# Attention with VectorE's sums one unit ahead of its shift, and a patch embedding that is loaded and spread in another order

## The chip, the cores and the metric

The kernel runs on one core of one Trainium2 chip. The time is the device time of one execution in microseconds (us). PE is TensorE, DVE is VectorE, ACT is ScalarE, POOL is GpSimd and SP is SyncE.

## The reference

One transformer block on 32 images with 16 image tokens and 32 text tokens each, width 256, in float32:

```python
x = _layernorm(_patchify(img, 16), ln1_w); x = x @ W.T          # patch embedding, 768 -> 256
h = concat([_layernorm(x, ln2_w) + sincos_2d, txt], axis=1)     # 48 tokens per image
h = h + attn(_layernorm(h))     # 16 heads of 16, causal; top-64 keys of 48 (late keys repeat the query's own)
h = h + ffn(_layernorm(h))      # shared FF 256-1024-256, plus the best 2 of 8 experts of that size
```

## The kernel before

All 1536 tokens are 12 tiles of 128 rows: in each of 4 rounds of 8 images there is one tile of image tokens and two of text. The program writes one instruction stream for each engine; an engine carries out its stream in order, and semaphores join the streams.

*Start.* For each round, `embed` of PE turns six 128x128 blocks of the patches (`px`) into PSUM, `turned` of DVE copies them to `pn_t`, and PE multiplies by `tw_t` in 12 matmuls. `statistics`, `variance` and `scale_patches` of DVE normalise the patches ahead of that; the inverse root is taken on POOL. DVE's second `embed` normalises the result into `h`. The rounds' text tiles are loaded into `h` directly. SP issues all loads of patches, projection weights (`w_t`) and text; ACT issues the constants, eight pieces of the attention bias (`bias3`) and a store of zeros to `rows` (3.9 MB), which waits for all text.

PE's order at the start is: embeddings 0, 1 and 2, the transposes of round 0's normalised rows (`transpose_xn`), embedding 3, and then round 0's projections, first scores and values.

*Attention.* A round has four units, numbered n = 0 to 15; a unit is four images with half of the heads. PE's loop is, per unit, `transpose_probs(n)`, `scores(n + 2)`, `attend(n)`, and then side work of the unit u of the round: transposes of the next round's rows and the router (u = 0), the next round's projections (u = 1 and 2), the output projection of the round before (u = 1), the next round's values and the transposes for the router (u = 3). DVE's loop is:

```python
n = UNITS * i + u
if n + 1 < UNITS * ROUNDS:
    shift(n + 1)          # add the bias, take maxima, subtract
denominators(n)           # sums of the exponents, reciprocal
...                       # side work: normalise, residual, spread, router
```

ACT takes `exps(n + 1)`, then `put(n)` (the turned probabilities to SBUF), `heads_out(n)` and copies of the side work. POOL multiplies exponents by reciprocals (`multiply(n)`), takes roots, adds the output bias and splits the first shared weights into two parts.

*Behind attention* come the router's ranks, a scatter of rows to the experts by POOL, and 43 tiles of feed-forward work on PE. Weights of up to two experts lie in a ring of two slots; the buffers of the start (`px`, `pn_t`, `tw_t`, `bias3`) share the SBUF of `xs` and `raw`, the landing place of weights, so POOL loads no weights until all embedding is done (`tok_done`).

Of the kernel before, what the change touches and what calls it, by code (L numbers as in the profile page):

```python
# [6 lines left out]
F32 = mybir.dt.float32  # L7
# [8 lines left out]
P = 128  # L16
# [73 lines left out]
def program(nc, a, out):  # L90
    ctx = ExitStack()
    with ctx:
# [30 lines left out]
        xf = sb("xf", [P, TILES, D])  # L123
        ring = sb("ring", [P, RING, 2 * SPLIT], F32R)
# [13 lines left out]
        bn = sb("bn", [P, 8, 6])  # L138
        mv = sb("mv", [P, 4, 2])
        ve = sb("ve", [P, 4])  # L140
        rstd = sb("rstd", [P, 4])
# [29 lines left out]
        with ExitStack() as early:  # L171
            def sb_early(name, shape):
                return early.enter_context(nc.sbuf_tensor(name, shape, F32))

            px = sb_early("px", [P, ROUNDS, PD])
            pn_t = sb_early("pn_t", [P, ROUNDS, KP, P])
            tw_t = sb_early("tw_t", [P, KP, D])
            bias3 = sb_early("bias3", [P, THIRDS, SEQ])
# [3 lines left out]
        with ExitStack() as middle:  # L182
# [23 lines left out]
            "c0_loaded", "c_loaded", "px0_loaded", "px_loaded", "tw_loaded", "tri_loaded", "w_loaded", "txt_loaded",  # L206
            "raw1_loaded", "raw2_loaded",
            "b1_0", "b1_1", "b2_0", "b2_1", "w_hi", "w_lo", "pad_set",
            "bias3_loaded", "bias_set", "v_zeroed", "bq_set", "zeroed", "zero_set", "fill_set", "vec_step", "pool_set", "ve_tok", "rstd_tok", "ve_tail", "rstd_tail",
            "w_put", "pn_ready", "pn_tr", "pn_put", "tok_mm", "tok_done",  # L210
# [44 lines left out]

        block = ctx.enter_context(nc.Block())
# [19 lines left out]
        def _(sp):  # L276
            sp.dma_start(px[:, 0], a["patches"][0:P, :]).then_inc(S["px0_loaded"], 16)
            sp.dma_start(tw_t[:], a["tok_w"].rearrange("(k p) d -> p k d", p=P)).then_inc(S["tw_loaded"], 16)
            for i in range(1, ROUNDS):
                sp.dma_start(px[:, i], a["patches"][P * i:P * (i + 1), :]).then_inc(S["px_loaded"], 16)  # L280
            for n, name in enumerate(("wq", "wk", "wv", "wo")):
                sp.dma_start(w_t[:, n], a[name].rearrange("(k p) d -> p k d", p=P)).then_inc(S["w_loaded"], 16)

            for i in range(ROUNDS):
                sp.dma_start(h[:, R_TILES * i + 1:R_TILES * i + 3, :],
                             a["txt"].rearrange("b s d -> (b s) d")[2 * P * i:2 * P * (i + 1)]
                             .rearrange("(n p) d -> p n d", p=P)).then_inc(S["txt_loaded"], 16)
# [1182 lines left out]
```

## Time and profile before

| | |
|---|---|
| median of 3 runs | 507.05 us (504.65 to 508.65) |
| the profiled execution | 508.86 us, of which the span from first to last instruction is 506.1 us |
| busy, share of the span | PE 438.5 us (87%), DVE 267.0 (53%), POOL 265.0 (52%), ACT 169.1 (33%) |
| chain that ended last | PE 51%, POOL 5%, issue 4%, DMA 4% |

A share of busy time is a mean over stages with different limits. The kernel has three: the start until the first transposes of probabilities at 53.18 us, attention until about 173 us, and the rest.

### The profile page before, as it was taken

What the parts mean: (1) busy time and instruction counts of PE and PEld (TensorE: products, weight loads), DVE (VectorE), ACT (ScalarE), POOL (GpSimd) and SP (SyncE); (2) the same over time, 40 slices, a digit from 0 to 9 for tenths busy, and PEclk for the clock granted to TensorE, in tenths of its full rate; (3) what the DMA queues carried; (4) which work ended last, traced back from release to release, by engine and by line L of the source; (5) the groups of instructions that cost most, each with busy time, mean ns of one, the idle gap of its engine ahead of it and who ended that gap; (6) DMA issues with size and microseconds to landing.
All of it is one profiled execution on the core that took longest, in us unless ns stands there. A gap on an engine that the chain in (4) does not pass through costs nothing.

```text
span 506.1 us, 14610 instructions
## 1 busy us (share of the span) xinstructions
PE 438.5 (87%) x5002; PEld 378.0 (75%) x5003; DVE 267.0 (53%) x723; ACT 169.1 (33%) x386; POOL 265.0 (52%) x280
## 2 busy tenths in 40 slices
PE   3788687987887597996999999999999999999970
PEld 2555565766576476996999989998989999999970
DVE  5546354383736367653555445455544544555672
ACT  0122354353432214332333333333333333333320
POOL 4215433162142421778998989978874660001771
PEclk9898798797978577998999999999999999999995
DMA  8856000010010006331555645645474211111443
GB/s 267 281 178 243 33 4 3 3 34 4 3 44 4 32 14 226 119 111 63 186 168 172 213 167 183 213 153 166 140 242 126 83 44 39 41 41 48 119 139 110
DMA packets 33160, 56.42 MB, mean 111 GB/s; under 512 B 4384, under 2 KB 24352, under 8 KB 33120
## 3 DMA queue, kind: packets, MB, share of 16 engines
q0 software_dynamic: 9664, 33.82, 20.4%
q1 hardware_dynamic: 17536, 17.37, 10.6%
q10 hardware_dynamic: 5920, 4.65, 2.9%
q8 instruction: 30, 0.49, 0.4%
q14 instruction: 10, 0.08, 0.1%
HBM read 41.41 MB, written 14.42 MB: 110 GB/s over the span
## 4 chain that ended last, share of the span: by engine, by line
PE 51%; POOL 5%; issue 4%; DMA 4%; DVE 2%; ACT 1%; SPq 0%; DVEq 0%
PE ps L1324 40%; PE ps L1353 6%; POOL rows L481 5%; PE ps L1315 2%; DMA xs<-rows 2%; DMA raw<-ys,slot_i 1%; PE ps L1175 1%; DVE h L1017 1%; PE ps L1198 1%; DMA rows<-xf,slot_i 0%; ACT xf_t L602 0%; PE ps L1187 0%; PE ps L1226 0%; POOL pr L432 0%; DVE h_lo L988 0%
## 5 line engine op out<-in xcount | busy, mean ns | idle before, releaser
L1324 PE MATMUL ps<-ring,h_hi 128*128 (+1 forms) x672 | 130.6, 288 | 0.0
L1324 PE MATMUL ps<-ring,x_hi 128*128 (+1 forms) x344 | 121.6, 415 | 2.6 <-issue 2.5
L1324 PEld LDWEIGHTS ps<-ring,h_hi 128*128 128x128 f32 x672 | 107.1, 191 | 0.2 <-issue 0.2
L376 POOL TENSOR_TENSOR ring<-raw,ring 128x1024 fp32r<-128x1024 f32 x40 | 95.9, 2398 | 3.0
L1324 PE MATMUL ps<-ring,h_lo 128*128 (+1 forms) x336 | 94.8, 282 | 0.0
L650 ACT CAST h_hi<-ps 128x512 fp32r<-128x512 f32 x84 | 45.2, 590 | 118.6 <-PE ps L1353 118.6
L1324 PEld LDWEIGHTS ps<-ring,x_hi 128*128 128x128 f32 x344 | 66.4, 193 | 17.1 <-issue 3.1
L980 DVE TENSOR_TENSOR hp<-ps,b1s 128x512 f32<-128x512 f32 x86 | 58.7, 690 | 32.2 <-ACT hg L659 22.0
L1324 PE MATMUL ps<-ring,x_lo 128*128 (+1 forms) x172 | 69.0, 401 | 0.0
L1324 PEld LDWEIGHTS ps<-ring,h_lo 128*128 128x128 f32 x336 | 64.2, 191 | 0.0
L988 DVE TENSOR_TENSOR h_lo<-ps,h_hi 128x512 fp32r<-128x512 f32 x84 | 54.1, 685 | 15.1 <-ACT h_hi L650 15.0
L995 DVE TENSOR_TENSOR y<-ps,b2s 128x256 f32<-128x256 f32 x38 | 16.1, 424 | 79.8 <-PE ps L1324 79.8
L432 POOL TENSOR_TENSOR pr<-lg,rs 128x64 f32<-128x64 f32 (+2 forms) x48 | 18.9, 419 | 67.3 <-DVE rs L802 67.3
L507 POOL DMA_INDIRECT raw<-ys,slot_i x24 | 23.5, 981 | 54.9 <-DMA ys<-y 47.9
L659 ACT ACTIVATE hg<-hp 128x512 f32<-128x512 f32 x86 | 50.1, 638 | 0.1
L1353 PE MATMUL ps<-ident,hg 128*128 128x128 f32 x344 | 44.6, 273 | 0.0
L371 POOL TENSOR_SCALAR ring<-raw 128x1024 fp32r<-128x1024 f32 x40 | 42.1, 1053 | 0.6
L1353 PEld LDWEIGHTS ps<-ident,hg 128*128 128x128 f32 x344 | 38.7, 141 | 0.1
L1324 PEld LDWEIGHTS ps<-ring,x_lo 128*128 128x128 f32 x172 | 33.6, 195 | 6.3
L644 ACT CAST x_hi<-ps 128x256 fp32r<-128x256 f32 x43 | 16.0, 373 | 65.4 <-PE ps L1315 65.4
L397 POOL TENSOR_TENSOR rstd<-ve,half 128x3 f32<-128x3 f32 (+1 forms) x12 | 10.4, 863 | 50.8 <-DVE ve L768 33.4
L481 POOL DMA_INDIRECT rows<-xf,slot_i x24 | 24.6, 1025 | 16.7 <-issue 16.7
(134 smaller groups left out, 562.3 us busy)
## 6 DMA issues: line engine op xcount, KB each, us to landing
raw<-in_exp_w POOLq DMA_DIRECT2D x16, 1024.0 KB, 6.2
raw<-in_shared_w POOLq DMA_DIRECT2D x4, 1024.0 KB, 5.9
b1s<-in_exp_b POOLq DMA_DIRECT2D x8, 512.0 KB, 6.8
rows<-xf_s ACTq DMA_DIRECT2D x1, 3968.0 KB, 13.2
xs<-rows SPq DMA_DIRECT2D x31, 128.0 KB, 2.1
ys<-y SPq DMA_DIRECT2D x31, 128.0 KB, 1.7
px<-in_patches SPq DMA_DIRECT2D x4, 384.0 KB, 6.4
own<-xf SPq DMA_DIRECT2D x4, 384.0 KB, 3.5
```

The source lines that it names most:

```text
L371: g.tensor_scalar(dst(0), piece, 1.0, 0.0, ALU.mult, ALU.add).then_inc(S["w_hi"], 1)
L376: g.tensor_tensor(dst(SPLIT), piece, dst(0).bitcast(F32), ALU.subtract).then_inc(S["w_lo"], 1)
L432: g.tensor_tensor(pr[:, n % 2, t, :, 0:w], third(lg, n, t), rs[:, n % 2, t].unsqueeze(2).broadcast_to([P, QUAD, w]), ALU.mult)\
L481: g.indirect_dma_start(rows, bass.IndirectOffsetOnAxis(slot_i[:, c, j:j + 1], 0), xf[:, j, :], None).then_inc(S["scattered"], 16)
L507: g.indirect_dma_start(yr[:, n % YR_BUFS, c, :], None, ys, bass.IndirectOffsetOnAxis(slot_i[:, c, j:j + 1], 0))\
L650: s.copy(hidden(t)[0][:, 4 * n:4 * n + 4].rearrange("p k c -> p (k c)"), ps[:, 2 + n, :])\
L659: s.activation(hg[:, 512 * n:512 * (n + 1)], hp[:, 512 * n:512 * (n + 1)], ACT.Gelu)\
L980: e.tensor_tensor(hp[:, 512 * n:512 * (n + 1)], ps[:, n, :], b1s[:, bass.ds(s_, 1), 512 * n:512 * (n + 1)] .rearrange("p o f -> p (o f)"), ...
L988: e.tensor_tensor(lo[:, 4 * n:4 * n + 4].rearrange("p k c -> p (k c)"), ps[:, 2 + n, :], hi[:, 4 * n:4 * n + 4].rearrange("p k c -> p (k c ...
L995: e.tensor_tensor(y[:], ps[:, 4, 0:D], b2s[:, bass.ds(s_, 1), :] .rearrange("p o f -> p (o f)"), ALU.add).then_inc(S["y_ready"], 1)
L1324: ins = t_.matmul(dst, x_part[:, k, :], w_part, start=(k, c) == (0, 0), stop=(k, c) == (chunks - 1, 2))
L1353: last = t_.transpose(ps[:, 2 + n, P * k:P * (k + 1)], hg[:, c:c + P], ident[:])
```

## The change

VectorE's loop takes `denominators(n)` ahead of `shift(n + 1)`. The start keeps only the embeddings of rounds 0 and 1; those of rounds 2 and 3 stand in PE's, ACT's and DVE's streams inside the first and third unit of round 0 (their statistics and last step on DVE in the second and fourth). Each tile has its own load semaphore, statistics and root. `turned` moves from DVE to ACT. SP loads in the order patches 0, embedding weights, text 0, query and key weights, patches 1, value weights, the eight pieces of bias (before on ACT), text 1, patches 2 and 3, the rest, and then issues the store of zeros. POOL clears `pr` and `v` between roots instead of first of all, adds the output bias later, and splits the shared weights in rounds 1 to 3. The buffers of the start lie under slot 0 of the ring; `xs` and `raw` have SBUF of their own, the first shared weights go to slot 1, and every slot index changes place accordingly (not shown).

Buffers and banks, then SP:

```diff
+            px = sb_early("px", [P, ROUNDS, PD])
+            pn_t = sb_early("pn_t", [P, ROUNDS, KP, P])
+            tw_t = sb_early("tw_t", [P, KP, D])
+            bias3 = sb_early("bias3", [P, THIRDS, SEQ])
...
+        TOK_BANK = {0: (2, 3, 5), 1: (2, 3, 4), 2: (6, 7, 7), 3: (6, 7, 7)}
         block = ctx.enter_context(nc.Block())
...
+            load_patches(0)
+            sp.dma_start(tw_t[:], a["tok_w"].rearrange("(k p) d -> p k d", p=P)).then_inc(S["tw_loaded"], 16)
+            load_text(0)
+            load_projection(0, "wq", "wq_loaded")
+            load_projection(1, "wk", "wq_loaded")
+            load_patches(1)
+            load_projection(2, "wv", "wv_loaded")
+            for j in range(HALF):
...
+            load_text(1)
+            for i in range(2, ROUNDS):
+                load_patches(i)
+            load_projection(3, "wo", "wv_loaded")
+            for i in range(2, ROUNDS):
+                load_text(i)
...
+            sp.wait_ge(S["zero_set"], 1)
+            sp.dma_start(rows.rearrange("(t p) d -> p t d", p=P)[:],
+                         xf_s[:, 0, :].unsqueeze(1).broadcast_to([P, SLOT_TILES, D])).then_inc(S["zeroed"], 16)
```

POOL:

```diff
+            token_root(0)
+            g.memset(pr[:], 0.0).then_inc(S["pr_zeroed"], 1)
+            token_root(1)
+            g.memset(v[:], 0.0).then_inc(S["v_zeroed"], 1)
+            token_root(2)
+            token_root(3)
+            head_root(0)
+            token_root(4)
+            token_root(5)
             pool.wait_ge(S["bias3_loaded"], 16 * HALF)
...
-            pool.wait_ge(S["tok_done"], 1)
             for layer in range(2):
                 load_raw(0, layer)
+            head_root(1)
...
+                    n = UNITS * i + u
+                    multiply(n)
+                    if i == 0 and u == 1:
+                        token_root(6)
+                        head_bias(0)
+                    if i == 0 and u == 2:
+                        head_bias(1)
+                    if i == 0 and u == 3:
+                        token_root(7)
+                    if after and before and u == 0:
                         head_bias(i + 1)
```

ACT:

```diff
-            for j in range(HALF):
-                act.dma_start(bias3[HS * j:HS * (j + 1)],
-                              a["c_bias"][0:SEQ].rearrange("(t q) k -> q t k", q=THIRD)).then_inc(S["bias3_loaded"], 16)
...
-            act.wait_ge(S["zero_set"], 1)
-            act.wait_ge(S["txt_loaded"], 16 * ROUNDS)
-            act.dma_start(rows.rearrange("(t p) d -> p t d", p=P)[:],
-                          xf_s[:, 0, :].unsqueeze(1).broadcast_to([P, SLOT_TILES, D])).then_inc(S["zeroed"], 16)
...
+            def turned(i):
+                for c, (lo, hi) in enumerate(((0, 4), (4, KP))):
+                    act.wait_ge(S["pn_tr"], 2 * i + c + 1)
+                    s.copy(pn_t[:, i, lo:hi].rearrange("p k c -> p (k c)"), ps[:, TOK_BANK[i][c], 0:P * (hi - lo)])\
+                        .then_inc(S["pn_put"], 1)
...
+                    if i == 0 and u == 0:
+                        turned(2)
...
+                    if i == 0 and u == 2:
+                        turned(3)
```

DVE:

```diff
+            def image_stats(k, i):
+                dve.wait_ge(S["tok_mm"], i + 1)
...
+            def embed(i):
+                dve.wait_ge(S["c_loaded"], 16 * C_LOADS)
...
+                e.scalar_tensor_tensor(h[:, R_TILES * i, :], ps[:, TOK_BANK[i][2], 0:D], t_mv[:, c, 0:1], ln2_w[:],
+                                       ALU.subtract, ALU.mult).then_inc(S["tok_read"], 1)
+                dve.wait_ge(S["tok_read"], i + 1)
+                ch.ends(e.scalar_tensor_tensor(h[:, R_TILES * i, :], h[:, R_TILES * i, :], t_rstd[:, c:c + 1],
+                                               pos[:], ALU.mult, ALU.add))
...
-            dve.wait_ge(S["txt_loaded"], 16 * ROUNDS)
-            spread(0, "ve_ready")
+            dve.wait_ge(S["txt0_loaded"], 16)
+            for n in range(1, R_TILES):
+                tile_stats(0, n)
+            patch_stats(1, 1)
+            dve.wait_ge(S["c_loaded"], 16 * C_LOADS)
...
+            scale_patches(1)
+            image_stats(2, 0)
+            patch_stats(3, 2)
+            embed(0)
+            spread(0, "ve_ready", tiles=(0,))
+            scale_patches(2)
             head_normalise(0)
-            turned(3)
...
-            embed(1, ROUNDS)
...
+            image_stats(4, 1)
+            patch_stats(5, 3)
+            embed(1)
+            scale_patches(3)
+            head_spread(1)
             dve.wait_ge(S["bias_set"], THIRDS)
             shift(0)
-            spread(1, "ve_ready")
             for i in range(ROUNDS):
                 before, after = i > 0, i + 1 < ROUNDS
                 for u in range(UNITS):
                     n = UNITS * i + u
+                    denominators(n)
                     if n + 1 < UNITS * ROUNDS:
                         shift(n + 1)
-                    denominators(n)
                     if after and u == 0:
                         head_normalise(i + 1)
+                    if i == 0 and u == 1:
+                        image_stats(6, 2)
+                        embed(2)
+                    if i == 0 and u == 3:
+                        image_stats(7, 3)
+                        dve.wait_ge(S["tri_loaded"], 16)
+                        ch.ends(e.tensor_copy(tri[:], sm_tri))
+                        ch.settled()
+                        e.memset(ones[:], 1.0).then_inc(S["tok_done"], 1)
+                        embed(3)
```

PE:

```diff
+            def turn_patches(i):
+                pe.wait_ge(S["pn_ready"], i + 1)
+                if i == 1:
+                    pe.wait_ge(S["pn_put"], 2)
+                elif i > 1:
+                    pe.wait_ge(S["xn_put"], xn_puts(1, 3))
+                if i == 3:
+                    pe.wait_ge(S["q_put"], PAIR * KD * 2)
+                    pe.wait_ge(S["k_put"], KD * 2)
...
+                if i == 1:
+                    pe.wait_ge(S["tok_read"], 3)
...
+                if i == 1:
+                    pe.wait_ge(S["tok_read"], ROUNDS)
...
+                if n == 0:
+                    pe.wait_ge(S["tok_read"], 2)
...
-            for i in range(ROUNDS - 1):
+            for i in range(2):
+                turn_patches(i)
                 embed(i)
             for n in range(R_TILES):
                 transpose_xn(0, n)
-            pe.wait_ge(S["xn_put"], xn_puts(0, 3))
-            embed(ROUNDS - 1)
-            pe.wait_ge(S["w_loaded"], 16 * 4)
+            pe.wait_ge(S["wq_loaded"], 16 * 2)
...
+            pe.wait_ge(S["wv_loaded"], 16 * 2)
...
+                    if i == 0 and u == 0:
+                        turn_patches(2)
+                        embed(2)
...
+                    if i == 0 and u == 2:
+                        turn_patches(3)
+                        embed(3)
```

## Rows read from the trace of the kernel before

**Rows 1.** Stretches: limits, length, busy per engine (instructions), PE's clock, DMA share, GB/s.

```profile
53.18:82.94 29.76, 24.76 (x703) 18.64 (x704) 13.42 (x54) 12.71 (x35) 12.86 (x21) 0.83 0.01 4
82.94:113.28 30.34, 26.16 (x721) 20.16 (x720) 18.01 (x67) 14.44 (x42) 11.00 (x20) 0.89 0.05 16
113.28:150.00 36.72, 29.97 (x735) 23.89 (x734) 17.33 (x79) 14.63 (x43) 11.78 (x21) 0.81 0.06 17
150.00:173.00 23.00, 15.38 (x499) 12.74 (x498) 13.13 (x61) 7.33 (x21) 8.68 (x15) 0.78 0.06 20
173.00:506.10 333.10, 308.72 (x2050) 278.37 (x2050) 175.56 (x369) 111.50 (x226) 201.37 (x173) 0.95 0.39 126
```

**Rows 2.** The start in order of time (start, length, [idle before, releaser]).

```profile
1.07 3.51 POOL L348 MEMSET v<- 128x4096 f32 x1
...
5.58 5.34 ACTq L523 DMA_DIRECT2D bias<-in_c_bias  x8
...
10.22 5.46 PE L1116 MATMUL ps<-tw_t,pn_t 128*128 128x256 f32 x12 [0.99 <-DVE pn_t L709]
...
10.26 2.86 DVE L687 BATCH_NORM_STATS2 bn<-px 128x6 f32<-128x384 f32 x6 [0.18 <-DMA px<-in_patches]
...
16.47 1.85 DVE L702 TENSOR_SCALAR px<-px,mv,rstd 128x768 f32<-128x768 f32 x3
...
19.30 4.54 PE L1116 MATMUL ps<-tw_t,pn_t 128*128 128x256 f32 x12 [1.23 <-DVE pn_t L709]
...
27.85 1.06 DVE L772 TENSOR_SCALAR xn<-h,mv,rstd 128x256 f32<-128x256 f32 x3 [0.97 <-POOL rstd L397]
...
28.41 1.06 PE L1132 MATMUL ps<-ident,xn 128*128 128x128 f32 x6 [0.16 <-DVE xn L772]
...
30.53 0.87 PE L1108 MATMUL ps<-ident,px 128*128 128x128 f32 x6 [1.06 <-ACT xn_t L545]
...
32.30 2.86 PE L1116 MATMUL ps<-tw_t,pn_t 128*128 128x256 f32 x12 [0.90 <-DVE pn_t L709]
...
34.99 2.74 PE L1148 MATMUL ps<-xn_t,w_t 128*128 128x384 f32 x8
```

**Rows 3.** DMA issues over the span: out<-in, size, us to landing.

```profile
rw<-in_rw ACTq DMA_DIRECT2D x1, 8.0 KB, 9.6
```

**Rows 4.** In order of time: a unit of round 0.

```profile
60.12 1.17 PE L1226 MATMUL ps<-ident,pr 128*112 128x128 f32 x6 [1.54 <-POOL pr L432]
...
63.07 0.56 DVE L785 TENSOR_TENSOR lg<-ps,attn_bias 128x384 f32<-128x384 f32 x1 [4.20 <-PE ps L1215]
...
63.82 2.90 PE L1148 MATMUL ps<-xn_t,w_t 128*128 128x384 f32 x8
...
64.98 0.67 DVE L800 TENSOR_REDUCE sm<-lg 128x4 f32<-128x64 f32 x3
...
67.16 0.87 PE L1226 MATMUL ps<-ident,pr 128*112 128x128 f32 x6 [0.45 <-POOL pr L432]
```

**Rows 5.** In order of time: units 6 and 7, of round 1.

```profile
99.48 0.82 PE L1226 MATMUL ps<-ident,pr 128*112 128x128 f32 x6
...
101.98 2.85 PE L1148 MATMUL ps<-xn_t,w_t 128*128 128x384 f32 x8
...
108.55 3.72 PE L1161 MATMUL ps<-w_t,xn_t 128*128 128x256 f32 x16
```

**Rows 6.** In order of time: waits of PE in rounds 0, 1 and 2.

```profile
77.52 0.37 PE L1244 MATMUL ps<-p_t,v 48*32 48x48 f32 x9 [1.75 <-issue]
...
88.96 1.53 PE L1226 MATMUL ps<-ident,pr 128*112 128x128 f32 x6 [2.35 <-POOL pr L432]
...
131.01 1.29 DVE L808 TENSOR_TENSOR h<-ps,h 128x256 f32<-128x256 f32 x3 [2.85 <-PE ps L1175]
...
140.65 1.53 PE L1226 MATMUL ps<-ident,pr 128*112 128x128 f32 x6 [3.70 <-POOL pr L432]
```

**Rows 7.** In order of time: VectorE's subtractions while GpSimd splits weights.

```profile
109.29 1.65 DVE L791 TENSOR_TENSOR lg<-lg,mx 128x64 f32<-128x64 f32 x3
```

More of the change, by code:

```diff
@@ L276, in _ @@
         def _(sp):
[L277 to L282, printed above, removed]
@@ L681, in _, with variance @@
             ch = Chain(dve, S["vec_step"])
-            def statistics(parts, i, sources):
-                for c, src in enumerate(sources):
-                    ch.ends(e.bn_stats(bn[:, parts * i + c, :], src))
-            def pixels(i):
-                return [px[:, i, PD // 2 * c:PD // 2 * (c + 1)] for c in range(2)]
-            def variance(first, last, parts):
+            def variance(k, c, parts):
+                assert TOK_ROOTS[k] == c
                 ch.settled()
-                for i in range(first, last):
-                    ch.ends(e.bn_aggr(mv[:, i, :], bn[:, parts * i:parts * (i + 1), :]))
+                ch.ends(e.bn_aggr(t_mv[:, c, :], t_bn[:, c, 0:parts, :]))
@@ L697, in variance, with patch_stats @@
                 ch.settled()
-                e.tensor_scalar(ve[:, first:last], mv[:, first:last, 1], EPS, None, ALU.add)\
-                    .then_inc(S["ve_tok"], 1)
+                e.tensor_scalar(t_ve[:, c:c + 1], t_mv[:, c, 1:2], EPS, None, ALU.add).then_inc(S["ve_tok"], 1)
+            def patch_stats(k, i):
+                dve.wait_ge(S[f"px{i}_loaded"], 16)
+                for c in range(2):
+                    ch.ends(e.bn_stats(t_bn[:, i, c, :], px[:, i, PD // 2 * c:PD // 2 * (c + 1)]))
+                variance(k, i, 2)
@@ L712, in embed @@
-            def embed(first, last):
-                for i in range(first, last):
-                    ch.ends(e.scalar_tensor_tensor(h[:, R_TILES * i, :], ps[:, 1 + i, 0:D], mv[:, i, 0:1], ln2_w[:],
-                                                   ALU.subtract, ALU.mult))
-                ch.settled()
-                for i in range(first, last):
-                    ch.ends(e.scalar_tensor_tensor(h[:, R_TILES * i, :], h[:, R_TILES * i, :], rstd[:, i:i + 1],
-                                                   pos[:], ALU.mult, ALU.add))
@@ L1115, in embed @@
                 for k in range(KP):
[L1116 removed]
+                    last = t_.matmul(ps[:, TOK_BANK[i][2], 0:D], pn_t[:, i, k, :], tw_t[:, k, :], start=k == 0,
+                                     stop=k == KP - 1)
                 last.then_inc(S["tok_mm"], 1)
```

183 lines of the change are left out of this document (81 added, 102 removed).

## The prediction

> **What bounds the kernel now.** I read the granted clock and busy time by stage first, then the start in order of time, then one unit of attention in order of time. The stage view shows that PE is the limit behind attention (308.72 us busy of 333.10) and nearly so inside it, with 5.0, 4.2, 6.7 and 7.6 us of PE idle in rounds 0 to 3 [rows 1]. The first 53.18 us are the other stage where time is lost: PE there waits for VectorE, VectorE for PE, in a chain.
>
> In the start the reader should see three things [rows 2]. The patches have all landed by 10.26, so the loads do not hold the chain; VectorE takes the statistics of images 1 to 3 in one piece (2.86 us) and scales all three (1.85) ahead of the second embedding, whose matmuls start only at 19.30. Round 0's normalisation waits until 27.85, behind a third embedding that round 0 doesn't use. Then, between its transposes at 28.41 and its first projection at 34.99, PE runs a fourth: 1.06 waited, 0.87 of transposes, 0.90 waited, 2.86 of matmuls.
>
> In a unit of round 0 the reader should see who is late [rows 4]: probabilities transposed at 60.12, shift of the unit after next from 63.07, sums only behind it at 64.98, next transposes at 67.16. The sums need nothing of that shift. From sums to transposes is 2.18 us; the shift in front of them is 1.91.
>
> **The change part by part.**
>
> *Start.* The first embedding's matmuls ran 10.22 to 15.68 [rows 2]. Their input is now copied by ACT while VectorE scales the weights, so they end up to 1 us earlier; I take 14.7 to 15.7. VectorE scales patch tile 1 behind a wait for ACT's seven constants. The last of these was issued just before 5.58 and took 9.6, so 15.2 at the latest [rows 2, 3]; bq and one scaling (a third of 1.85) end at 16.0. Transposes (0.87 to twice that), ACT's copies (0.90, the wait seen for VectorE's) and then the second embedding at its old 4.54 end near 22.5. VectorE meanwhile does image 0's statistics, patch tile 2's (a third of 2.86 and two small steps, 1.4), the embedding, one tile's statistics, one scaling and the normalisation: about 6.3 us from 16.0, done near 22.3. So PE goes on at 22.5 with the normalised transposes, and 2.12 later (30.53 − 28.41) with the projection: 24.6 instead of 34.99, **−10.4**. What follows up to the first transposes has the same order as before. Ends: −8 if patch tile 2, now behind text, three projections and eight small bias loads on SP's queue, comes 2.4 late (those eight took 5.34 us to issue on ACT); −12 if the second embedding runs like the last one, 2.86.
>
> Moves at nothing here: the clearing of v (3.51 us) now sits between two roots on GpSimd and may hold image 0's root by half a microsecond, which the 22.5 of PE covers; the bias copies, the zero store and the first shared weights move on queues whose readers come after 24.6, the store's and the weights' after round 1 begins. If that cover went, each would cost at most its own time. The waits added for the values' weights, the banks' reads (tok_read) and pr come late enough, except where told below.
>
> *Round 0* takes both moved embeddings on PE's in-order queue. The nearest rows are the fourth embedding's: 1.06 + 0.87 + 0.90 + 2.86 = 5.7 each [rows 2]. A unit is 2.50 at full clock up to its side work and 3.70 at half [rows 4, 5]. Unit by unit: the first serialises now, since shift(1) stands behind the sums of unit 0, which wait for its exponent: 2.50, 0.87 for round 1's transposes, 5.7, and some 0.4 of waiting for the copy that now queues behind the next exponent, 9.5 us. The second is 2.50 + 2.85 = 5.4; the third 2.50 + 2.85 + 5.7 = 11.0; the fourth 2.50 + 3.72 + a stall of 1.75 with no releaser that I leave in place [rows 5, 6] = 8.0. Sum 33.9 against 29.76, +4.1; some of it at half clock, so **+5**. Ends +3 and +14 (all at half clock: 4 × 1.2, 2 × 2.6 for the embeddings, and 9.4 us of projections and values stretched as 5.46 to 2.86, less the third that already is). Behind the projection's wait for image 2 (tok_read) stand all of round 1's queries: VectorE's statistics, root and first product take about 2.3 us, covered by 2.50 of the unit's own matmuls; were it not, the rest of 2.3 shows.
>
> *Rounds 1 to 3* only gain by the order of sums and shift. In round 1, transposes that waited 2.35 for the probabilities find them ready [rows 6]: −2.0, −0.6 in the next unit that then runs less at half clock, −1.1 in the third: **−3.5** of 4.2 idle. In round 2 a chain stays: residual at 131.01, its statistics, router choice, then the shift, sums and transposes at 140.65, after 3.70 of waiting [rows 6]. Only the shift leaves it: −1.9. The rest is clock: T at half costs up to 1.2 per unit and more in side work; I take **−3.5** between −2 and −7. Round 3 has the same chain (about 4 us of its 7.6 idle) and one such stall of 1.75, so **−2**, between −1 and −4.
>
> Here a collision is added: the shift now runs directly behind the reciprocal, while GpSimd multiplies that unit's probabilities. Beside a GpSimd operation the three subtractions took 1.65 us [rows 7]; without one a whole shift is 1.91, of which the addition is 0.56 and the maxima, like the sums, 0.67 [rows 4], which leaves 0.7. The subtractions start about 1.2 us into the shift, when the 1.1 us multiplication is ending, so I charge nothing; the other end is 0.9 in each of the three or four units where VectorE ends last, 3.6. "SBUF — State Buffer", section "Who interferes with whom", of the Trainium skill says that a VectorE instruction with two SBUF inputs and a GpSimd one that reads SBUF exclude each other for the whole instruction; the row at 109.29 agrees in kind, and by it the sum would be up to 3.6 smaller.
>
> *Everything behind attention* keeps order and work; slot 0 and 1 of the ring only change places. It moves as a whole: 0, with ±2 for transfers.
>
> **Sum**: −10.4 + 5 − 3.5 − 3.5 − 2 = −14.4. The profiled execution took 508.86 (span 506.1), 1.8 above the median of the runs, 507.05. So 494.5 in its terms, 492.6 by the median; I say **492.5**.
>
> **The rivals.**
>
> *PE back at full clock* (484). The granted clock was 0.83, 0.89, 0.81 and 0.78 in the four rounds, a mean of two levels, 1.2 and 2.4 GHz [rows 1]; the half-rate unit at 88.96 follows a wait of 2.35, the full-rate one at 99.48 follows work without one [rows 5, 6]. If the new order leaves no long waits, rounds 1 to 3 shrink to their full-rate work: in round 1 4 × 2.50, three projections at 2.85 (the output's among them), values 3.72 and some 2.7 of transposes and short waits, 25 against 30.34; in round 2 some 4.3 more for the router and the stall, 29.3 against 36.72; −4 in round 3; with +4.1 in round 0 and −10.4 that is −23.0, 484 by the median. Against it: the stall without releaser and the residual chain stay. "TensorE: Matmul & The Clock Gate", Part 1, of the Trainium skill says that the halved clock is the resting state and that steady work lifts it; the two units agree.
>
> *PE's queue was full anyway* (505). If the idle in rounds 1 to 3 is made of round trips that another wait takes over, the swap gains nothing there, and the embeddings are merely moved: 2 × 5.7 and 0.7 for the longer second wait, less the 3.2 of round 0's idle that isn't the stall, is +8.9, against −10.4: −1.5, 505.5. For it: PE is 82 to 86% busy in rounds 0 to 2. Against: the idle that [rows 4, 6] name ends with probabilities, that is with VectorE's order.
>
> *The moved embeddings bring the clock down* (518), the slower side. Inside PE's queue each embedding waits twice for another engine. If that keeps PE at 1.2 GHz through rounds 0 and 1, round 0 is +14 instead of +5 and round 1 loses 4 × 1.2 and 0.9 of 12.3 us of projections and values in the 78% that ran at full rate, about +12: −14.4 + 9 + 12 + some 4 of the same in round 2 = +11, 518 by the median. It decides once more than all of round 0 is at half clock. Against it: the fourth embedding ran at full rate right behind its waits of 1.06 and 0.90 (2.86 for its matmuls) [rows 2].
>
> **How the numbers follow.** Forecast 0.52 (486 to 499), full clock 0.24, full queue 0.18 (500 to 510), clock down 0.06. Within 1%, 502 to 512, is what this kernel's measurement can't tell from no change: 0.14, most of the full queue. Slower 0.06; faster 0.80. The range 481 to 506 leaves out the far end of the full clock (0.07), the upper part of the full queue (0.06) and the clock brought down (0.06).
>
> **What would show it.** In the profile after: the first projection near 24.6 and the first probabilities' transposes 10 us earlier; sums starting right behind the exponent and not behind a shift; the first and third unit of round 0 at 9 to 11 us; the wait for probabilities ahead of the transposes gone in round 1, and left in the residual units of rounds 2 and 3; the time from the end of attention to the end unchanged. I am wrong if patch tile 2 or the constants land later than 17, if PE's clock over rounds 0 and 1 falls below 0.75, or if the stage behind attention changes by more than 2 us.

## The result and the profile after

The changed kernel took 511.83 us (median of 12 runs) against 507.61 of the kernel before on the same chip: ratio 1.0088, 95% interval 1.0061 to 1.0116. It is slower by 0.9%, where 492.5 was forecast and 481 to 506 given as the range. The profiled execution took 511.8, its span is 510.0.

The stages of the changed kernel, cut at the first transposes of probabilities of each round as in [rows 1] (the columns are the same):

```profile
48.50:90.78 42.28, 36.06 (x738) 27.33 (x739) 20.60 (x72) 14.69 (x40) 11.84 (x23) 0.76 0.01 3
90.78:117.31 26.53, 23.95 (x721) 18.56 (x720) 19.01 (x67) 14.35 (x42) 13.49 (x23) 1.00 0.06 19
117.31:151.74 34.43, 29.07 (x734) 23.05 (x733) 21.20 (x79) 14.42 (x43) 13.74 (x22) 0.85 0.06 19
151.74:175.90 24.16, 16.34 (x499) 13.72 (x497) 13.59 (x61) 7.27 (x20) 8.54 (x15) 0.76 0.06 19
175.90:510.00 334.10, 308.33 (x2053) 280.00 (x2050) 177.76 (x369) 111.53 (x226) 200.40 (x173) 0.95 0.39 126
```

Against [rows 1] the start is 4.7 shorter (48.50 for 53.18), round 0 is 12.5 longer, rounds 1 and 2 are 3.8 and 2.3 shorter, round 3 is 1.2 longer and the rest 1.0. The forecast had −10.4, +5, −3.5, −3.5, −2 and 0. So three stages missed: start, round 0 and round 3.

The start, VectorE and then GpSimd, in order of time:

```profile
6.38 1.71 DVE L747 TENSOR_SCALAR px<-px,t_mv,t_rstd 128x768 f32<-128x768 f32 x1 [0.77 <-POOL t_rstd L434]
...
15.20 3.84 DVE L747 TENSOR_SCALAR px<-px,t_mv,t_rstd 128x768 f32<-128x768 f32 x1 [0.46 <-POOL t_rstd L434]
...
22.99 0.67 DVE L747 TENSOR_SCALAR px<-px,t_mv,t_rstd 128x768 f32<-128x768 f32 x1
```

```profile
6.31 1.37 POOL L437 MEMSET pr<- 128x1536 f32 x1
...
15.10 3.52 POOL L439 MEMSET v<- 128x4096 f32 x1
```

The same scaling of the same size takes 0.67 alone, 1.71 and 3.84 beside GpSimd's two clearings, and ends within half a microsecond of each clearing's end. PE from the first projection on:

```profile
27.36 2.82 PE L1196 MATMUL ps<-xn_t,w_t 128*128 128x384 f32 x8 [1.20 <-ACT xn_t L586]
...
38.22 0.85 PE L1265 MATMUL ps<-k_t,qx 32*32 32x48 f32 x28 [4.70 <-issue]
39.00 2.66 PE L1196 MATMUL ps<-xn_t,w_t 128*128 128x384 f32 x4
41.50 3.62 PE L1211 MATMUL ps<-w_t,xn_t 128*128 128x256 f32 x16
48.50 1.53 PE L1276 MATMUL ps<-ident,pr 128*112 128x128 f32 x6 [3.39 <-POOL pr L469]
```

The projection comes at 27.36 (24.6 was forecast). In the middle of the second unit's scores PE then stands 4.70 us with no releaser, and 3.39 us ahead of the first probabilities. The third unit of round 0, PE, then VectorE and GpSimd around 67:

```profile
67.53 0.87 PE L1276 MATMUL ps<-ident,pr 128*112 128x128 f32 x6
...
71.14 0.81 PE L1296 MATMUL ps<-p_t,v 48*32 48x48 f32 x64 [1.73 <-ACT p_t L626]
71.88 4.54 PE L1196 MATMUL ps<-xn_t,w_t 128*128 128x384 f32 x8
77.18 0.84 PE L1152 MATMUL ps<-ident,px 128*128 128x128 f32 x6 [0.76 <-ACT k_t L604]
78.75 2.86 PE L1162 MATMUL ps<-tw_t,pn_t 128*128 128x256 f32 x12 [0.73 <-ACT pn_t L574]
81.45 0.82 PE L1276 MATMUL ps<-ident,pr 128*112 128x128 f32 x6
```

```profile
67.43 2.35 DVE L815 TENSOR_TENSOR lg<-lg,mx 128x64 f32<-128x64 f32 x3
```

```profile
67.43 2.14 POOL L462 TENSOR_TENSOR h<-h,bo 128x256 f32<-128x256 f32 x3
```

The three subtractions of a shift (0.7 by the estimate at [rows 4]) take 2.35 beside the bias of round 1. The exponent behind them comes late, ACT's copies behind that, PE waits 1.73 and runs the projection at half clock (4.54 for 2.85). The embedding itself costs 0.76 + 0.84 + 0.73 + 2.86 = 5.2 here, a little under its price (5.7).

### The profile page after: what moved, and what is told of

It is laid out like the page before. It is cut to its first block, busy times and chain, and to the rows that moved or that the text cites. A ratio compares the mean times of both kernels' runs of the same rounds, so it can differ in the third digit from the quotient of the medians.

```text
span 510.0 us, 14631 instructions
## 1 busy us (share of the span) xinstructions
PE 439.2 (86%) x5002; PEld 381.0 (75%) x5003; DVE 277.5 (54%) x719; ACT 172.0 (34%) x394; POOL 265.6 (52%) x284
## 3 DMA queue, kind: packets, MB, share of 16 engines
HBM read 41.41 MB, written 14.42 MB: 109 GB/s over the span
## 4 chain that ended last, share of the span: by engine, by line
PE 44%; POOL 9%; issue 5%; DMA 5%; DVE 2%; ACT 0%; DVEq 0%; POOLq 0%; SPq 0%
PE ps L1382 35%; PE ps L1411 5%; POOL rows L526 4%; POOL raw L552 4%; DMA xs<-rows 3%; PE ps L1373 2%; DMA raw<-ys,slot_i 1%; PE ps L1225 1%; PE ps L1248 1%; DMA rows<-xf,slot_i 0%; DVE h L1054 0%; ACT xf_t L643 0%; PE ps L1237 0%; DMA ys<-y 0%; PE ps L1276 0%
## 5 line engine op out<-in xcount | busy, mean ns | idle before, releaser
L1382 PE MATMUL ps<-ring,h_hi 128*128 (+1 forms) x672 | 132.9, 291 | 0.9 <-DVE h_lo L1025 0.9
L1382 PE MATMUL ps<-ring,x_hi 128*128 (+1 forms) x344 | 119.3, 408 | 2.5 <-issue 2.5
L1382 PEld LDWEIGHTS ps<-ring,h_hi 128*128 128x128 f32 x672 | 109.0, 194 | 1.2 <-issue 1.1
L1382 PE MATMUL ps<-ring,h_lo 128*128 (+1 forms) x336 | 95.9, 286 | 0.0
L1017 DVE TENSOR_TENSOR hp<-ps,b1s 128x512 f32<-128x512 f32 x86 | 58.6, 690 | 28.3 <-ACT hg L706 22.9
L1382 PEld LDWEIGHTS ps<-ring,h_lo 128*128 128x128 f32 x336 | 65.3, 194 | 0.0
L526 POOL DMA_INDIRECT rows<-xf,slot_i x24 | 23.8, 992 | 18.3 <-issue 18.3
L423 POOL TENSOR_TENSOR rstd<-ve,half 128x3 f32<-128x3 f32 x8 | 7.3, 909 | 41.2 <-DVE ve L788 41.2
```

Source lines behind the costliest of these rows:

```text
L526: g.indirect_dma_start(rows, bass.IndirectOffsetOnAxis(slot_i[:, c, j:j + 1], 0), xf[:, j, :], None).then_inc(S["scattered"], 16)
L1017: e.tensor_tensor(hp[:, 512 * n:512 * (n + 1)], ps[:, n, :], b1s[:, bass.ds(s_, 1), 512 * n:512 * (n + 1)] .rearrange("p o f -> p (o f)"), ...
L1382: ins = t_.matmul(dst, x_part[:, k, :], w_part, start=(k, c) == (0, 0), stop=(k, c) == (chunks - 1, 2))
```

## The experiments

Each stands beside the kernel before on the same chip. The stages are read as above, from one profiled execution of each kernel (round 3 as its first three units); executions of one kernel lie up to some 7 us from their median, so a stage difference counts only with a row that explains it. The chips differ by up to 2 us in the kernel before, so times are compared by the ratio.

| kernel | median us | ratio to before, 95% | start | round 0 | round 1 | round 2 | round 3 |
|---|---|---|---|---|---|---|---|
| before | 507.6 | 1 | 53.2 | 29.8 | 30.3 | 36.7 | 19.8 |
| changed | 511.8 | 1.0088 (1.0061–1.0116) | 48.5 | 42.3 | 26.5 | 34.4 | 21.1 |
| A swap alone | 496.9 | 0.9791 (0.9759–0.9823) | 51.6 | 26.2 | 25.4 | 32.8 | 22.9 |
| B swap undone | 523.2 | 1.0310 (1.0239–1.0381) | 50.2 | 40.0 | 37.4 | 38.5 | 21.3 |
| C clearings first | 508.7 | 1.0025 (0.998–1.007) | 46.1 | 37.1 | 27.3 | 35.6 | 21.1 |
| D weights later | 507.5 | 1.0016 (0.9982–1.005) | 43.7 | 40.7 | 28.7 | 34.7 | 21.4 |
| E exponent first | 506.6 | 0.9988 (0.9949–1.0027) | 47.0 | 39.3 | 26.5 | 34.6 | 21.1 |
| F bias earlier | 506.1 | 0.9975 (0.9948–1.0002) | 50.0 | 33.4 | 27.6 | 33.3 | 19.5 |
| G four mends | 500.5 | 0.9896 (0.9857–0.9935) | 39.1 | 35.7 | 30.5 | 36.1 | 21.0 |
| H embeddings in head | 494.0 | 0.9771 (0.9724–0.9819) | 42.8 | 29.9 | 26.6 | 34.3 | 21.5 |
| I H, loads spread | 490.2 | 0.9648 (0.9604–0.9692) | 41.4 | 26.9 | 26.9 | 34.7 | 21.4 |
| J G, loads spread | 497.1 | 0.9838 (0.978–0.9895) | 38.6 | 35.8 | 29.4 | 34.3 | 21.1 |
| K A, GpSimd waits | 494.8 | 0.9750 (0.9701–0.9799) | 49.7 | 26.5 | 25.0 | 32.0 | 20.9 |
| L H, GpSimd waits | 494.1 | 0.9740 (0.9696–0.9784) | 41.3 | 31.7 | 26.6 | 31.8 | 19.4 |
| M I, GpSimd waits | 490.7 | 0.9662 (0.9613–0.9711) | 41.1 | 28.2 | 29.1 | 34.6 | 21.2 |
| N changed, GpSimd waits | 509.3 | 1.0082 (1.0047–1.0117) | 50.5 | 35.7 | 26.7 | 34.8 | 21.4 |

**A and B, the order of sums and shift by itself.** A is the kernel before with

```
+                    denominators(n)
                     if n + 1 < UNITS * ROUNDS:
                         shift(n + 1)
-                    denominators(n)
```

> The kernel before with one line moved: VectorE takes a unit's sums ahead of the shift of the next unit; start, loads, embeddings and buffers stay as before. Theory 1, as the prediction has it: rounds 1 to 3 gain 3.5, 3.5 and 2 us and round 0 a little over nothing, so 498 to 500 against 507.6. Theory 2, the order gains in one place and loses in another, since the subtraction of a shift now runs beside GpSimd's work (2.1 to 2.4 us where 0.7 is its own): between 504 and 508. Theory 3, PE was full anyway: within 1 us of 507.6.

B is the changed kernel with the same line put back.

> The changed kernel with one line moved back: VectorE shifts the next unit ahead of the sums again; loads, embeddings and buffers stay as changed. With the swap alone the kernel before took 496.9. Theory 1, the swap is worth the same in the changed kernel: 520 to 523 against 511.8, so that everything else in the change costs some 14 us by itself. Theory 2, the swap and the moved embeddings take the same idle time of PE, and the embeddings' waits hide part of the old order: 513 to 516, and the other parts cost only 6 to 9. Theory 3, the swap hurts in the changed kernel, because subtractions now run beside GpSimd's bias and pieces: at or below 511.

Theory 1 comes nearest both times, with A 1 us below its range and B at its upper end: the swap is worth 2.1% (10.6 us) in the kernel before and 2.2% in the changed one. The places are not all those of the forecast: in A's profile rounds 0, 1 and 2 are 3.5, 5.0 and 4.0 shorter, and the three units of round 3 are 3.1 longer. All else in the change therefore costs 3.1%, some 16 us, where the prediction gave it a gain.

**C, the clearings.** The two GpSimd memsets go back ahead of the first root.

```
+            g.memset(v[:], 0.0).then_inc(S["v_zeroed"], 1)
+            g.memset(pr[:], 0.0).then_inc(S["pr_zeroed"], 1)
             g.memset(xn_t[:, :, :, SEQ:], 0.0).then_inc(S["fill_set"], 1)
...
             token_root(0)
-            g.memset(pr[:], 0.0).then_inc(S["pr_zeroed"], 1)
             token_root(1)
-            g.memset(v[:], 0.0).then_inc(S["v_zeroed"], 1)
```

> The changed kernel with GpSimd's two clearings, of v (3.5 us) and of the probabilities (1.4 us), back ahead of the first root, where they were before the change. In the changed kernel they stand between two roots, and VectorE's scalings of the patches beside them took 1.71 and 3.84 us where the others take 0.67. Theory 1, the two engines exclude each other: both scalings return to 0.67, the first projection comes 4.2 us earlier (27.4 to about 23.2), and the time falls by 3 to 4.2, to 508 or less. Theory 2, the scalings are late for another reason (a load under way, the time of the wait counted in): they stay above 1.5, and the time stays within 1 us of 511.8. Theory 3, roots are delayed by the two clearings now ahead of them: the first projection comes less than 2 us earlier although the scalings are short.

VectorE's two scalings and PE in this kernel:

```profile
6.88 0.68 DVE L747 TENSOR_SCALAR px<-px,t_mv,t_rstd 128x768 f32<-128x768 f32 x1 [1.29 <-POOL t_rstd L436]
...
14.78 0.68 DVE L747 TENSOR_SCALAR px<-px,t_mv,t_rstd 128x768 f32<-128x768 f32 x1 [0.46 <-POOL t_rstd L436]
```

```profile
23.79 2.82 PE L1196 MATMUL ps<-xn_t,w_t 128*128 128x384 f32 x8 [1.10 <-ACT xn_t L586]
...
35.02 0.85 PE L1265 MATMUL ps<-k_t,qx 32*32 32x48 f32 x28 [5.08 <-issue]
```

Theory 1: both scalings take 0.68 and the projection starts at 23.79, 3.6 earlier than in the changed kernel and 0.8 before the 24.6 that was forecast; the time fell by 0.6% (3.2). The first transposes gain only 2.4 of the 3.6; of the rest 0.4 is the stall, which grew to 5.08.

**D, the loads of the first shared weights.** They are issued behind GpSimd's second multiplication instead of ahead of the loop.

```
-            for layer in range(2):
-                load_raw(0, layer)
...
+                    if i == 0 and u == 1:
+                        for layer in range(2):
+                            load_raw(0, layer)
+                        for o in range(RING):
+                            for layer in range(2):
+                                load_bias(o, layer)
```

> The changed kernel with the loads of the first shared weights (two 128-row pieces and eight broadcast biases, issued by GpSimd between 29.6 and 34.6 us) moved behind GpSimd's second multiplication, in round 0's second unit. In the changed kernel PE stands 4.70 us without a releaser at 38.22, where the kernel before stood 1.53 at the same point of the program. Theory 1, PE's instructions come late because the loads fill the DMA engines: the stall falls to about 1.5, the values and the first transposes come 3 us earlier, and 2 to 3 us of it reach the end (509). Theory 2, the stall belongs to the place in the program and not to the loads: it stays above 4 and the time within 1 us of 511.8. In either case the stall may come back where the loads are now, in round 0, and eat the gain.

PE in the head and in unit 2:

```profile
34.83 0.53 PE L1266 MATMUL ps<-k_t,qx 32*32 32x48 f32 x28 [1.79 <-issue]
...
65.42 0.39 PE L1266 MATMUL ps<-k_t,qx 32*32 32x48 f32 x9 [2.56 <-issue]
```

Theory 1: 4.70 became 1.79 where the loads had been, and the time fell by 0.7%. A new stall of 2.56 appeared in unit 2, but not beside the loads, which had ended by 59. The stalls by the last columns (clock, DMA share, GB/s), first the one of the changed kernel, then those in H and I below, then the new one of D:

```profile
33.00:38.20 5.20, 0.52 (x53) 0.38 (x42) 1.93 (x7) 0.22 (x1) 1.60 (x3) 0.97 1.02 377
```

```profile
63.50:67.20 3.70, 0.05 (x4) 0.00 (x0) 2.48 (x10) 0.00 (x0) 2.09 (x5) 0.57 0.87 287
```

```profile
63.20:64.50 1.30, 0.08 (x9) 0.01 (x3) 1.27 (x7) 0.00 (x0) 0.72 (x2) 1.00 0.00 0
```

```profile
62.86:65.42 2.56, 0.00 (x1) 0.00 (x1) 1.21 (x5) 1.27 (x3) 0.74 (x4) 0.88 0.00 0
```

With DMA full PE stands 4.70 and 3.67, with DMA idle 1.22, but 2.56 in D with DMA idle too, and what holds PE there stays open. At the place of the 4.70 the kernels divide cleanly: with the loads there (the changed kernel, B, C, E, F and N) PE stands 4.70 to 5.43, with the loads elsewhere (D, G and J) 1.70 to 2.09.

**E, the exponent ahead of the values' copies on ACT.**

```
+            exps(0)
             values(0, 0)
             values(0, 1)
-            exps(0)
```

> The changed kernel with ACT taking the first unit's exponent ahead of its copies of round 0's values. In the changed kernel that exponent starts at 45.68, with the shift done at about 36 and PE idle for 3.39 ahead of the first transposes at 48.50. Theory 1, the copies hold it: the first transposes come 2 to 3.4 us earlier relative to the values' matmuls, the first unit keeps more of its clock (13.59 us at half, 10 at full), and the time falls by 3 to 5, to 507 to 509. Theory 2, the first attend waits for the same copies and takes the idle over: 511 to 512.

PE's end of the head:

```profile
43.54 3.62 PE L1211 MATMUL ps<-w_t,xn_t 128*128 128x256 f32 x16
47.02 0.87 PE L1276 MATMUL ps<-ident,pr 128*112 128x128 f32 x6
47.82 1.09 PE L1265 MATMUL ps<-k_t,qx 32*32 32x16 f32 x96
49.07 0.81 PE L1296 MATMUL ps<-p_t,v 48*32 48x48 f32 x64 [0.16 <-ACT p_t L626]
```

Theory 1: the time fell by 1.0%, the wait of 3.39 is gone, attend waits 0.16, and the first transposes keep their clock (0.87 for 1.53). The kernel before has that wait too, so it is no fault of the change. PE in the kernel before, with the stall at the same place of the program as the 4.70:

```profile
42.24 0.82 PE L1215 MATMUL ps<-k_t,qx 32*32 32x32 f32 x64 [1.53 <-issue]
...
53.18 1.07 PE L1226 MATMUL ps<-ident,pr 128*112 128x128 f32 x6 [3.48 <-POOL pr L432]
```

**F, the biases of rounds 0 and 1 two multiplications earlier on GpSimd.**

```
+            head_bias(0)
             for i in range(ROUNDS):
...
-                        head_bias(0)
-                    if i == 0 and u == 2:
-                        head_bias(1)
...
-                    if after and before and u == 0:
+                    if after and u == 0:
                         head_bias(i + 1)
```

> The changed kernel with GpSimd's bias for round 0 added ahead of its first multiplication and that for round 1 behind the first, each two multiplications earlier. In the changed kernel the subtraction of unit 3's shift (67.43, 2.35 us) runs beside the bias of round 1 (67.43, 2.14 us) and PE waits 1.73 for probabilities and then runs a projection at half clock (4.54 us where 2.85 is the full rate). Theory 1, that bias costs it: the subtraction falls under 1.2 us, the wait goes, round 0 takes 1.7 to 3.4 us less, and the time is 508 to 510. Theory 2, the subtraction meets GpSimd's multiplication instead: the time stays within 1 us of 511.8 and the subtraction stays above 1.5.

The subtraction of unit 3's shift, GpSimd's multiplication ahead of it, and PE in unit 2:

```profile
64.69 0.69 DVE L813 TENSOR_TENSOR lg<-lg,mx 128x64 f32<-128x64 f32 x3
```

```profile
63.62 1.12 POOL L469 TENSOR_TENSOR pr<-lg,rs 128x64 f32<-128x64 f32 x3 [2.03 <-DVE rs L824]
```

```profile
67.09 0.81 PE L1294 MATMUL ps<-p_t,v 48*32 48x48 f32 x64
67.83 2.85 PE L1194 MATMUL ps<-xn_t,w_t 128*128 128x384 f32 x8
```

The subtraction is back at 0.69; it starts just as a multiplication ends (64.74). The wait of 1.73 is gone, the projection runs at full clock, and the unit takes 10.6 instead of 13.9. The time fell by 1.1% (5.7), more than theory 1 said; 3.6 of round 0's 8.9 lie in unit 0, which this edit does not explain.

**K, L, M and N, the collision by itself.** GpSimd's side work waits for the next shift, in A, H, I and the changed kernel:

```
                     multiply(n)
+                    if n + 1 < UNITS * ROUNDS:
+                        pool.wait_ge(S["shifted"], THIRDS * (n + 2))
```

> The kernel before with the sums ahead of the shift (496.9 alone), and GpSimd's work of each unit behind its multiplication (biases, pieces of the split, copies of the residual) held until the next unit's shift is done. In the swap alone eight subtractions take 1.0 to 2.2 us beside such work, where 14 of 16 take 0.7 in the kernel before. Theory 1, the collision that the prediction charged at nothing costs up to 3.6: the subtractions fall to 0.7 and the time to 493 to 495. Theory 2, the longer subtractions are hidden behind PE's own matmuls in most units: the subtractions fall to 0.7 and the time stays within 1 us of 496.9. Theory 3, GpSimd's work, now later, holds its own next multiplication: 498 or more.

> The kernel with the four mends and the embeddings in the head (493.9), with the same wait of GpSimd for the next unit's shift. In it eight subtractions take 1.05 to 2.8 us and the transposes of unit 7 wait 1.58 for GpSimd. Theory 1, the collision costs: 489 to 492 and that wait is gone. Theory 2, hidden: within 1 us of 493.9. Theory 3, GpSimd later than the sums: 495 or more.

> The changed kernel with GpSimd's work of each unit (biases, pieces of the split, copies, roots) held until the next unit's shift is done, and nothing else. In the changed kernel eight or more subtractions take 1.2 to 2.8 us beside that work, and the bias moved two multiplications earlier gave 5.7 us. Theory 1, the collision that the prediction charged at nothing is the larger part of what rounds 0 to 3 lost: 503 to 507 against 511.8, as much as the earlier bias gave or more. Theory 2, only the bias of round 1 stood on the path, by delaying the work behind it: GpSimd's bias, later still, delays the next products and the time stays at 509 to 512. Theory 3, the wait costs: the roots of images 2 and 3 come later, and the time is 513 or more.

M has its expectation below, with I. The edit does part of what it should. In N the subtraction that the bias had lengthened to 2.35 takes 0.69, and those of 2.78, 1.93 and 1.47 in rounds 2 and 3 fall to 0.7; two of round 1 stay long, as they do in L and M, and K keeps one of 2.15 and one of 1.80. The first of N's, and one that stays:

```profile
66.03 0.69 DVE L817 TENSOR_TENSOR lg<-lg,mx 128x64 f32<-128x64 f32 x3
...
102.91 2.21 DVE L817 TENSOR_TENSOR lg<-lg,mx 128x64 f32<-128x64 f32 x3
```

Against the kernels without it the times stand at −0.4% (K), −0.3% (L), +0.1% (M) and −0.1% (N), each inside the intervals, which are some 3 us wide to either side. So the subtractions that were shortened had been mostly hidden: nothing to 2 us by the medians; those that stayed long are not tested. K's median lies in the range of its theory 1, L's in that of theory 2; the wait of unit 7 that L was to remove stays (1.65), behind a piece of the split on GpSimd (2.34) that stands ahead of the multiplication. Theory 1 of N is refuted and its time is that of theory 2. N's unit 2 takes 10.6 in its profile, as F's does, and its round 0 is 6.6 shorter than the changed kernel's, yet its time is the same within 0.1%: shorter units in one profile don't settle what F's 1.1% is made of, and that stays open.

**G, H, I and J, the parts put together.** G has C, E and F, and the raw loads behind the third multiplication, the biases behind the fourth.

> The changed kernel with the four mends together: clearings ahead of the first root, biases two multiplications earlier, the first exponent ahead of the values' copies, and the loads of the first shared weights behind GpSimd's third multiplication and its biases behind the fourth (behind the second they met a stall of 2.56 us in unit 2). One by one the first two and the loads gave 3.2, 5.7 and 3.6 us against the changed kernel. Theory 1, these are separate faults in a row: 494 to 499, the stretch up to the first transposes 9 to 12 us shorter than in the changed kernel and round 0 some 5 shorter; it then equals the swap alone (496.9), and the moved loads and embeddings gain about nothing beside it. Theory 2, the gains overlap, since each of them also restores PE's clock in the same units: 500 to 504. Theory 3, with all faults gone the prediction's start and order show in full: 490 to 493.

H is G with embeddings 2 and 3 in PE's waits of the head (PE's part of the edit; VectorE's, ACT's and GpSimd's steps move with it).

```
             for n in range(R_TILES):
                 transpose_xn(0, n)
+            turn_patches(2)
...
             project(0, 1, 0)
+            embed(2)
             project(0, 0, 1)
+            turn_patches(3)
             scores(0, 0)
+            embed(3)
```

> As the kernel with the four mends, but embeddings 2 and 3 taken out of round 0 again and put into the waits that PE has in the head (their transposes behind those of round 0's normalised tiles and behind the third projection, their matmuls behind the second projection and the first scores), in the banks of the first two. In round 0 each costs about 5.2: 0.85 and 2.86 of matmuls and 1.49 of waiting for ACT. Theory 1, the place inside attention is what costs: units 0 and 2 fall to 5.5, the head grows by 5 or less since part of the 3.71 of each lies in waits, and the time is 4 to 7 below the kernel with the four mends. Theory 2, the head's chain runs through VectorE and PE alike, and the head grows by 10: the same time within 1.5 us. Theory 3, the first shift and exponent are held by the embeddings' statistics and roots: slower by 3 or more.

I is H with a raw piece behind each of the first two multiplications and the biases behind the fifth and sixth; M adds the wait to it.

```
+                    if n < 2:
+                        load_raw(0, n)
+                    if n in (4, 5):
+                        for layer in range(2):
+                            load_bias(n - 4, layer)
```

> The kernel with the four mends and the embeddings in the head (493.9), with the two raw pieces loaded behind GpSimd's first and second multiplication and the four broadcast biases in pairs behind its fifth and sixth, instead of both pieces behind the third and all biases behind the fourth. In it PE stands 1.19 and 3.67 us without a releaser at 62.0 and 67.2, while these loads run, and the values behind run at half clock (4.67). Theory 1, the stall is PE's instructions queued behind those loads: it falls to 1 to 1.8 at 67, and the time to 490 to 492. Theory 2, the stall belongs to that place of the program, loads or not: it stays at 3 or more and the time within 1 us of 493.9. Theory 3, it comes back beside the new places (47 to 51, 75 to 80), and the time stays too.

> The last two edits together, on the kernel with the four mends and the embeddings in the head. Theory 1, stall and collision are separate costs: 486 to 490, the fastest of all here. Theory 2, one of them is hidden: the faster of the two by themselves, within 1 us.

J is G with I's loads; it differs from I in the place of the embeddings alone.

> The kernel with the four mends, embeddings 2 and 3 inside attention as in the change, and the loads of the first shared weights spread as in the fastest kernel so far (490.2, embeddings in the head): a piece behind each of GpSimd's first two multiplications, biases behind the fifth and sixth. It differs from that one in the place of the embeddings alone. Theory 1, inside attention each embedding adds its 3.71 us of PE and 1.49 of waiting to a full queue, and in the head some 4 of the two lie in waits: 495 to 498. Theory 2, the place costs nothing once the loads are out of the way: within 1 us of 490.2. Theory 3, the loads meet the embedding in unit 0 and a new stall appears there: 499 or more.

G gave 500.5, at the lower edge of theory 2: the single gains (0.6, 0.7, 1.0 and 1.1%) add to 3.5%, together they gave 1.9%; in its profile the start and round 0 are 9.4 and 6.6 shorter than in the changed kernel, but round 1 is 4.0 longer. H confirms theory 1 (−6.5 us), I theory 1 again: the stall before the values, PE in H and then in I,

```profile
67.22 0.40 PE L1290 MATMUL ps<-p_t,v 48*32 48x48 f32 x12 [3.67 <-issue]
67.55 5.32 PE L1205 MATMUL ps<-w_t,xn_t 128*128 128x256 f32 x16
```

```profile
64.48 0.31 PE L1288 MATMUL ps<-p_t,v 48*32 48x48 f32 x12 [1.22 <-issue]
64.72 3.72 PE L1203 MATMUL ps<-w_t,xn_t 128*128 128x256 f32 x16
```

fell from 3.67 to 1.22, and the values behind it run at full clock. J against I is the price of the place: 0.9838 for 0.9648, some 9.6 us, as the intervals stand 5 to 15. In the profiles round 0 is 35.77 for 26.87, +8.9, and the head 38.62 for 41.41, −2.8. M did not add to I. I, at 0.965, beats both kernels, and A by 1.5%. But I also has E's order of exponent and copies, which A lacks and which alone gave 1.0% in the changed kernel; A with E was not run, so how much of the 1.5% the changed loads and the earlier head are worth is not shown.

## Why the prediction failed, step by step

Of the 18.3 us of span between forecast (−14.4) and measurement (+3.9), 5.7 lie in the start, 7.5 in round 0, 3.2 in round 3, 1.2 in round 2 and 1.0 behind attention, less 0.3 in round 1.

*Start, −10.4, measured −4.7.* The failing sentence is "Moves at nothing here". The clearing of v did not "hold image 0's root by half a microsecond": it ended at 18.62, and that root started at 19.85, when its input came. Instead both clearings held VectorE's scalings, 1.0 and 3.2 us, on the chain itself, and C gave back 3.6 at the projection. I weighed the page "SBUF — State Buffer", section "Who interferes with whom", of the Trainium skill for two-input instructions only. The section also says that a one-input `tensor_scalar` can enter a mode in which it and GpSimd exclude each other for the whole instruction; the rows at 6.38 and 15.20 agree. And the loads of the first shared weights cost time before round 1 after all: PE stalled 4.70, instead of the 1.53 us among the same scores before, and D took 2.9 of it away. That these loads lengthen the stall is shown (4.70 to 5.43 with them, 1.70 to 2.09 without); that it is PE's instructions queueing behind them is argued only. The DMA view of 33.00 to 38.20 lists one packet each of two queues that it calls "instruction" beside 504 of the loads' queue, but no row shows for which engine, or that they were held up. With both repaired, J's first transposes stand at 38.62, 14.6 earlier than before; 3.4 of that is E's wait, so the working of the chain itself was right: VectorE was past the constants at 14.39 (15.2 at the latest was forecast), and C's projection stands at 23.79 (24.6). Yet even with all these faults out J stands at 0.984 of the kernel before, where the forecast was 0.971; its rounds 1 and 3 gain 1.0 and lose 1.3, for −3.5 and −2.

*Round 0, +5, measured +12.5.* Its mechanism and size hold once the faults are out: J's round 0 is 35.8, where 33.9 came out by units and 34.8 was taken, and of it the two embeddings are 8.9 (J against I; 10.2 in units 0 and 2 themselves), for 11.4 less what they cover. In the changed kernel units 0 and 2 took 13.6 and 13.9 for 9.5 and 11.0. Unit 2 is the bias's place: it takes 13.8 to 16.0 in the changed kernel, C, D and E, where the bias stands beside the subtraction, and 10.6 in F, G, J and N, where it doesn't. Unit 0 ran wholly at half clock (granted 0.51, embedding 5.12 for 2.86), as the +14 end had it; with the same code on PE it took 10.0 to 11.8 in the profiles of C, D, E, F and N, so why it ran so in this execution stays open.

*Rounds 1 and 2, −3.5 each, measured −3.8 and −2.3.* Right in place and cause. The transposes that waited 2.35 for probabilities [rows 6] now start without a wait, those that waited 3.70 wait 2.13, in the changed kernel:

```profile
94.30 0.84 PE L1276 MATMUL ps<-ident,pr 128*112 128x128 f32 x6
...
143.26 1.18 PE L1276 MATMUL ps<-ident,pr 128*112 128x128 f32 x6 [2.13 <-POOL pr L469]
```

*Round 3, −2, measured +1.2; +3.1 in its first three units with the swap alone.* The failing words are "Round 3 has the same chain": its last unit has no unit behind it, so in either order VectorE's loop has no shift ahead of that unit's sums. PE, then VectorE, around its last wait in the changed kernel:

```profile
161.90 3.95 PE L1225 MATMUL ps<-w_t,o_t 128*128 128x256 f32 x12
165.69 0.82 PE L1276 MATMUL ps<-ident,pr 128*112 128x128 f32 x6
167.18 0.81 PE L1296 MATMUL ps<-p_t,v 48*32 48x48 f32 x64 [0.68 <-ACT p_t L626]
172.82 1.53 PE L1276 MATMUL ps<-ident,pr 128*112 128x128 f32 x6 [4.84 <-POOL pr L469]
```

```profile
162.45 0.69 DVE L815 TENSOR_TENSOR lg<-lg,mx 128x64 f32<-128x64 f32 x3
165.09 1.29 DVE L832 TENSOR_TENSOR h<-ps,h 128x256 f32<-128x256 f32 x3 [1.95 <-PE ps L1225]
```

The shift is done at 163.1 and VectorE waits 1.95 for PE's output products; the residual, its statistics and the router's choice then run from 165.09 to the last probabilities 7.7 later. It is the same 7.7 as in the kernel before, whose residual and last wait are:

```profile
162.05 1.28 DVE L808 TENSOR_TENSOR h<-ps,h 128x256 f32<-128x256 f32 x3
```

```profile
169.78 1.53 PE L1226 MATMUL ps<-ident,pr 128*112 128x128 f32 x6 [4.05 <-POOL pr L432]
```

There is no shift in that chain to take out, so the swap gains nothing in it, and the products in front run partly at half clock (3.95 for 2.86; 4.76 in A).

*Collision of shift and GpSimd, charged at 0.* The reason given holds for most multiplications: the subtraction starts as one ends (F), and one of 1.31 at 114.38 overlaps one. The long rows, 1.47 to 2.78 where I had 1.65, stand beside GpSimd's other work, biases and pieces of the split, for which the working charged nothing. For those that K to N shortened the charge is right within 2 us by the medians; by the profiles unit 2 of round 0 is the place where it was not nothing.

*The rivals.* The time lies halfway between the full queue (505) and the clock brought down (518), and neither is what happened. The full queue had the swap gaining nothing, and the swap gained 10.6; that its price of the embeddings in round 0, +8.9, is J against I to the digit is luck. "Clock brought down" has its sign, but its point of decision, more than all of round 0 at half clock, is missed: the clock was 0.76 in round 0, with unit 0 alone at 0.51, and 1.00 in round 1.

## What to carry to other kernels

Ask of each moved instruction what runs beside it in its new place, on engines it shares no data with too: here two clearings and a load that isn't read until round 1 cost more than half of what the new order of the head gained. Test a change in its parts: one line held the whole gain (−2.1%) while the rest of the diff, made for the same end, cost 3.1%. Moving work from waits of a chain into a queue that is over 80% busy has a price: the same two embeddings took 2.8 us of the head and 8.9 of attention, in one profile each.

## What the hardware showed unexpectedly

A GpSimd memset, which reads nothing, held a VectorE `tensor_scalar` with one SBUF tensor until it ended: 0.67 us alone, 1.71 beside a memset of 1.37, 3.84 beside one of 3.52, and 0.68 again with the memsets moved (C). PE's stalls without releaser recur at the same place of the program in kernels with the same order on PE, and at a given place they are longer with DMA loaded: 1.22 at a DMA share of 0.00 and 3.67 at 0.87 at one, 1.70 to 2.09 at up to 0.02 and 4.70 to 5.43 at 1.02 to 1.04 at another. The load is not all of it: D's 2.56 came with DMA idle.
